# GpSimd's prologue subtractions tied to VectorE's, half of the rotation table copied on chip, and a new order of the first splits

### What is the reference?

```python
q = rope((x @ w_q.T).reshape(b, s, H, HD)); k = rope((x @ w_k.T).reshape(b, s, H, HD))
v = (x @ w_v.T).reshape(b, s, H, HD)                   # b=16, s=512, H=16, HD=16
att = softmax(einsum('bqhd,bkhd->bhqk', q, k) / sqrt(HD))
x = layernorm(x + einsum('bhqk,bkhd->bqhd', att, v).reshape(b, s, 256) @ w_o.T)
h = relu(einsum('btd,ndh->nbth', x, W_enc) + b_enc)    # 8 encoders of width 64
recon = einsum('nbth,nhd->nbtd', h, W_dec) + b_dec
a = argmin over n of mean((recon - x) ** 2)            # one adapter per sequence
mid = relu(x @ W_down[a] + b_down[a])
x = layernorm(x + x @ W_base + b_base + mid @ W_up[a] + b_up[a])
# rope: out_r = tr*cos - ti*sin, out_i = tr*sin + ti*cos
```

### Which lines change?

Five things are done. The cosine and sine tables are loaded for 64 partitions each, with a semaphore each, and ScalarE copies them to the other 64 (the two halves are equal). GpSimd's subtractions of the weights' remainders wait for steps of VectorE's turning, the one of the value weights is cut in two, and its stores for projection 0 are spread between them. TensorE's first value product waits for both pieces. VectorE takes `leave(1)` ahead of two products of projection 2, and `low_part(1)` ahead of the last. ScalarE copies the first two pieces of projection 3 ahead of the rounding of projection 2.

```diff
@@ SyncE
-            sp.dma_start(cos, cosT).then_inc(trig_in, 16)
-            sp.dma_start(sin, sinT).then_inc(trig_in, 16)
+            for k, w in enumerate((cosT, sinT)):
+                sp.dma_start(trig[0:64, k, :], w[0:64, :]).then_inc(trig_in[k], 16)
@@ GpSimd
-            for k, (w, whole) in enumerate(((wq, wq_raw), (wk, wk_raw))):
+            def low_qk(k, w, whole):
                 pool.wait_ge(wqkhi_st, k + 1)
                 low(w[:, LO, :, tok(1)], whole[:, :, tok(1)], w[:, HI, :, tok(1)], wqklo_st)
-            stack(pool, 0, POOL_ROWS[0], pool_stack_in)
-            pool.wait_ge(whi_st, 1)
-            low(wv[:, LO], wv_raw, wv[:, HI], wvlo_st)
+            def low_v(c):
+                pool.wait_ge(whi_st, 1)
+                low(wv[:, LO, c], wv_raw[:, c], wv[:, HI, c], wvlo_st)
+            pool.wait_ge(turn_st[0], 3)
+            low_qk(0, wq, wq_raw)
+            stack(pool, 0, POOL_ROWS[0][0:1], pool_stack_in)
+            pool.wait_ge(left_st[0], 1)
+            low_qk(1, wk, wk_raw)
+            pool.wait_ge(left_st[0], 2)
+            low_v(0)
+            stack(pool, 0, POOL_ROWS[0][1:2], pool_stack_in)
+            pool.wait_ge(turn_st[1], 3)
+            low_v(1)
+            stack(pool, 0, POOL_ROWS[0][2:3], pool_stack_in)
             stack(pool, 1, POOL_ROWS[1], pool_stack_in)
-            pool.wait_ge(trig_in, 16 * 2)
+            for k in range(2):
+                pool.wait_ge(trig_in[k], 16)
+            pool.wait_ge(trig_st, 2)
             rotate(POOL_ROPE[0])
@@ ScalarE
             high_x(0)
+            for k in range(2):
+                act.wait_ge(trig_in[k], 16)
+                copy(trig[64:P, k, :], trig[0:64, k, :]).then_inc(trig_st, 1)
...
             middle_part(1)
+            store_qk(3, 0)
+            store_qk(3, 1)
             high_part(2)
-            for piece in range(3):
-                store_qk(3, piece)
+            store_qk(3, 2)
             middle_part(2)
@@ VectorE
             split(1, wk, wk_raw, 0)
-            dve.wait_ge(trig_in, 16 * 2)
-            for piece in range(4):
+            dve.wait_ge(trig_in[0], 16)
+            dve.wait_ge(trig_st, 1)
+            turn(0, 0)
+            dve.wait_ge(trig_in[1], 16)
+            dve.wait_ge(trig_st, 2)
+            for piece in range(1, 4):
                 turn(0, piece)
...
             turn(1, 3)
-            for piece in range(3):
+            turn(2, 0)
+            leave(1)
+            for piece in range(1, 3):
                 turn(2, piece)
-            leave(1)
+            low_part(1)
             turn(2, 3)
-            low_part(1)
             leave(2)
@@ TensorE, first value product
-                    pe.wait_ge(wvlo_st, 1)
+                    pe.wait_ge(wvlo_st, EC)
```

More of the change, by code:

```diff
@@ L277, in build @@
         x_in = [[sem(f"x_in{b}{c}") for c in range(EC)] for b in range(B)]
-        trig_in = sem("trig_in")
+        trig_in = [sem(f"trig_in{k}") for k in range(2)]
+        trig_st = sem("trig_st")
         const_in = sem("const_in")
```

### Where does the old version spend its time?

One profiled execution on the slowest core, in us unless ns is written; L12 is line 12 of the kernel. 1 busy time (PEld: TensorE's weight loads), 2 busy tenths in 40 slices (PEclk: granted clock), 3 DMA queues, 4 the chain that ended last, 5 costly groups with the idle time before them and its releaser, 6 DMA issues.

```text
span 219.1 us, 4232 instructions; the slowest of 8 cores (217.2 to 219.1 us)
## 1 busy us (share of the span) xinstructions
PE 195.5 (89%) x1564; PEld 129.8 (59%) x1564; DVE 143.2 (65%) x325; ACT 121.6 (56%) x261; POOL 63.7 (29%) x76
## 2 busy tenths in 40 slices
PE   7779786799997898998999999899998999999990
PEld 2456454276543444554578655477867646999870
DVE  3596994657769668878862988975674450356355
ACT  4036371489888879756564655747447488203110
POOL 2081857784578664511000000100000110011003
PEclk9969998579999999997999999999999999999998
DMA  4934576200266342266000000000000001000102
GB/s 141 271 105 149 117 190 206 75 1 1 51 167 196 104 114 75 56 179 108 2 3 0 0 6 0 0 4 1 0 4 1 3 15 36 0 0 4 48 0 96
DMA packets 16344, 13.86 MB, mean 63 GB/s; under 512 B 3666, under 2 KB 14867, under 8 KB 16259
## 3 DMA queue, kind: packets, MB, share of 16 engines
q1 hardware_dynamic: 16132, 13.14, 21.8%
q0 software_dynamic: 192, 0.46, 0.7%
HBM read 6.12 MB, written 1.05 MB: 33 GB/s over the span
## 4 chain that ended last, share of the span: by engine, by line
PE 60%; DVE 15%; ACT 8%; POOL 7%; issue 5%; DMA 3%; SPq 1%; DVEq 0%; ACTq 0%; POOLq 0%
PE work L1058 23%; PE ps_o L1058 14%; PE ps_s L1058 11%; PE ps_m L1058 9%; DVE mx L804 5%; DMA trig<-sinT 3%; ACT pr L572 3%; ACT turning L565 2%; DVE x L881 1%; ACT parts L565 1%; POOL turning L514 1%; POOL turning L516 1%; POOL turning L513 1%; POOL xt L488 1%; PE work L1176 1%
## 5 line engine op out<-in xcount | busy, mean ns | idle before, releaser
L804 DVE TENSOR_REDUCE mx<-ps_m 128x1 f32<-128x512 f32 x128 | 84.9, 686 | 34.7 <-PE ps_m L1058 33.6
L572 ACT ACTIVATE pr<-ps_s 128x512 f32<-128x512 f32 x128 | 74.6, 599 | 39.6 <-PE ps_s L1058 38.4
L1058 PE MATMUL ps_m<-ks,qs 96*128 96x512 bf16 x128 | 51.5, 404 | 6.1 <-DVE mx L804 3.5
L1058 PE MATMUL ps_s<-qs,ks 98*128 98x256 bf16 x256 | 50.7, 282 | 3.8 <-ACT pr L572 3.3
L525 POOL TENSOR_TENSOR rstd<-ve,mhalf 128x1 f32<-128x1 f32 x16 | 8.5, 549 | 113.5 <-DVE ve L876 113.5
L1058 PEld LDWEIGHTS ps_s<-qs,ks 98*128 98x128 bf16 x256 | 18.2, 100 | 24.8 <-ACT pr L572 12.2
L1058 PE MATMUL ps_o<-pr,vs 128*17 128x256 f32 x512 | 30.7, 380 | 0.0
L1058 PE MATMUL work<-xt,wqkv 128*128 128x512 f32 (+1 forms) x60 | 26.0, 507 | 3.4 <-POOL wqkv L488 1.9
L1058 PEld LDWEIGHTS ps_m<-ks,qs 96*128 96x128 bf16 x128 | 12.8, 101 | 17.2 <-DVE mx L804 12.4
L1058 PEld LDWEIGHTS ps_o<-pr,vs 128*17 128x17 f32 x512 | 13.4, 97 | 14.2 <-issue 4.6
L565 ACT ACTIVATE parts<-turning 128x512 bf16<-128x512 f32 (+1 forms) x20 | 10.8, 545 | 19.4 <-POOL turning L516 11.8
(11 more groups left out here) (132 smaller groups left out, 247.0 us busy)
## 6 DMA issues: line engine op xcount, KB each, us to landing
ks<-parts SPq DMA_DIRECT2D x22, 128.0 KB, 2.4
qs<-parts SPq DMA_DIRECT2D x12, 128.0 KB, 2.3
qs<-parts SPq DMA_DIRECT2D x21, 64.0 KB, 2.0
xraw<-xT SPq DMA_DIRECT2D x4, 256.0 KB, 3.9
x<-x SPq DMA_DIRECT2D x1, 1024.0 KB, 6.7
out<-x SPq DMA_DIRECT2D x4, 256.0 KB, 2.2
turning<-wup SPq DMA_DIRECT2D x1, 520.0 KB
x<-decT SPq DMA_DIRECT2D x1, 512.0 KB, 7.7
```

The lines of the kernel that those rows point to most:

```text
L572: nc.scalar.activation(pr[:, i % PR_RING, k % 2, 2 * (k // 2):2 * (k // 2) + 2, :], ps_s[:, k % 2, :, :], ACT.Exp, scale=float(HD) ** -0.5 ...
L804: nc.vector.tensor_reduce(mx[:, h // HC, k % 2, h % HC:h % HC + 1], ps_m[:, k % 2, :], AX_X, ALU.max).then_inc(mx_st, 1)
L1058: return nc.tensor.matmul(dst, lhsT, rhs, start=first, stop=last, skip_group_check=True)
```

### What were the times without the change?

| | |
|---|---|
| median of 3 runs | 220.77 us (219.68 to 221.04) |
| profiled execution, its time | 220.9 us |
| its span on the slowest core (others) | 219.1 us (217.2 to 219.1) |
| granted TensorE clock, by core | 0.95 to 0.98 of full |
| TensorE busy | 195.5 us, 89% |
| VectorE busy | 143.2 us, 65% |
| ScalarE busy | 121.6 us, 56% |
| GpSimd busy | 63.7 us, 29% |

### What happened to the run time?

Change in run time: -0.43%.

The changed kernel takes 219.96 us (median of 20 runs, 219.09 to 221.35) where the kernel before, on the same chips, took 221.07: a ratio of 0.9957, 95% interval 0.9937 to 0.9976. The two medians are 1.11 us apart; by the ratio it is 0.95 us less, with 0.5 to 1.4 us in the interval.

What follows compares the result with a forecast made beforehand. Before the first row maxima, VectorE's chain was taken to bound the kernel. Keys stored 1.5 us sooner, first maxima 0.9 us sooner and a lasting lead gave 0.9 to 1.5 us off, likeliest 1.2: 219.6 us, range 218.4 to 220.9.

Steps and rivals of the forecast that it cites:

- the first maxima: First row maxima on TensorE, held by value products and filler: from 22.81 to 21.9 us, 0.9 us sooner.
- the second keys: Turning of the second keys on GpSimd, from 21.93 us: starts about 1.5 us sooner, shortening the second head group's wait.
- the halved table loads: Sine load halves but a ScalarE copy of about 0.6 us follows: VectorE starts 0 to 1 us sooner, say 0.4.
- The slow sum: VectorE's sum of the first keys' halves, 1.44 us beside GpSimd's subtraction, 0.69 without: 0.7 us off.
- The last store of the first keys: The first keys' last piece is stored some 1.5 us sooner, from VectorE's earlier start, faster sum and new order.
- the keys' subtraction ahead of the query products: On VectorE, it passes two query products of 0.42 us; with ScalarE's copy between, 0.4 us is counted.
- The lead should last: After the second group of heads the order is unchanged, so the lead lasts: 0.9 to 1.5 us off in sum.
- The strongest way to be wrong: GpSimd's waits delay weights' remainders to TensorE by a microsecond; filler and first maxima at 23.1 us, time 221.3 us.

### Why the prediction held, and where one of its steps missed

Forecast was a small gain, 219.6 us in a range of 218.4 to 220.9: 0.9 us sooner at the first maxima, up to 1.5 us at the second keys, and a lead that then lasts. Measured were 219.96 us and a ratio of 0.9957 (0.9937 to 0.9976), 0.95 us. The size and the sign hold. The step that carries the lead from the first maxima to the end does not.

**The main cause is the halved table loads.** With the halved cosine and sine loads and ScalarE's two copies alone in the kernel before, the ratio is 0.9964 (0.9941 to 0.9987). With all the rest and whole tables it is 1.0009 (0.9985 to 1.0033). The mean span of a core says the same: 0.6 us less with the halved tables alone, 0.2 us less with all the rest, 1.0 us less with both. The two tables together are 256 KB shorter, and they stand in SyncE's queue ahead of the second half of the query and key weights. So two things come forward (middle of the eight cores): VectorE's second product of the rotation, from 9.55 to 8.87 us, and ScalarE's rounding of the second weights, from 10.08 to 8.66 us. The prediction counted the first, as 0.4 us where it is 0.7, and not the second. The second counts too: with whole tables the second product still started at 9.07 us, only 0.2 us later than in the changed kernel, as each table now has its own semaphore, but the weights were rounded at 9.92 and VectorE's sum of the keys started at 14.18 us, where it was 13.66 in the changed kernel and 14.29 before.

**The slow sum: rightly read, but about half of it only moved.** The prediction took 0.7 us off the sum of the keys, as GpSimd would no longer work beside it. It went from 1.35 to 0.69 us in the middle of the cores. The sum has both inputs in SBUF and is slow while GpSimd subtracts in SBUF: 1.43 us in the two other kernels with GpSimd's old order, 0.69 us in all with the new one. The Trainium skill says so in "SBUF — State Buffer", section "Who interferes with whom": a VectorE instruction with two SBUF inputs contends with a GpSimd instruction that reads SBUF. By that rule, the traces agree. But GpSimd's subtractions for the second weights now stand beside two earlier steps of VectorE with two SBUF inputs, and these take 0.63 and 0.66 us in all eight cores, where they took 0.41 and 0.43 with the halved tables alone. From the second product to the sum VectorE needs 4.79 us where it needed 4.42. In time the part is not settled: with GpSimd's order alone put back the ratio is 0.9975 (0.9953 to 0.9998), which overlaps that of the changed kernel, and with this part kept and the whole tables back there is no gain.

**The last store of the first keys: the total right, its terms off.** Forecast 1.5 us sooner, it was issued 1.6 us sooner (19.03 to 17.40). The halved tables give 0.78 of that (counted as 0.4); the new order on VectorE and ScalarE, with the keys' subtraction ahead of the query products, 0.34 (counted as 0.4); GpSimd's new order 0.51 (counted as 0.7). That is the sequence in which the runs can be put, and the terms need not be the same in another.

**The first maxima: underestimated.** Forecast 0.9 us sooner, held by the values and the filler; they were 1.47 us sooner (22.90 to 21.43). They do stand directly behind the filler now. The products of the values started 0.33 us sooner, as assumed (15.68 to 15.35), but the filler ended 0.57 us sooner (21.73 to 21.16), where 0.3 had been counted, and the first maxima start right at its end, where the forecast left 0.1 us between.

**"The lead should last": the step that missed.** Of 1.47 us at the first maxima, 0.97 us is left at the second group of heads (34.29 to 33.32) and about 1.0 us in the mean span of a core (217.9 to 216.9). With four more filler products the first maxima came 1.0 us later and the kernel took no longer: a ratio of 0.9935 (0.9912 to 0.9959). So the start of the first maxima doesn't set the time. What the kernel waits for next is the stored second keys: in the middle of the cores the second group's first reduction starts 0.50 us after the last of their six stores has landed, in every kernel run. TensorE's wait ahead of it grew from 0.89 to 1.73 us. Their turning on GpSimd starts 1.3 us sooner (forecast 1.5), but their last store is issued only 0.65 us sooner, behind the stores of the second queries, the next inputs and the row of ones. The sum came out by luck: the second group happened to move by about as much as had been forecast for the first.

**What of that loss is open.** Issuing the stores sooner was not the cure. With two of the six given to GpSimd, the last was issued 1.4 us sooner, but from there to the first maximum of the second group it took 5.67 instead of 3.51 us, and the ratio was 1.0024 (1.0005 to 1.0044). The Trainium skill has it in "DMA: Bandwidth & Descriptors", section "Rules for kernel authors", that spreading transfers over issuing engines only saves issue time, as all run on the same 16 DMA engines. By that rule, the trace agrees: the issue came sooner, the landing did not. Which of the neighbours slowed the landing, the 1 MB of weights right behind or GpSimd's own queue, wasn't told apart. Nor does the second group's start alone set the end. With four more filler products it was 0.5 us later than in the changed kernel, and the time was not longer. With the two stores on GpSimd it was 0.3 us sooner than before the change and the mean core 0.65 us shorter, and yet the slowest core was 0.5 us longer. What the slowest cores have in common is in the last section.

**The strongest way to be wrong did not decide it.** It was said that GpSimd's new waits could hand the weights' remainders to TensorE too late and end the filler 1 us later. The filler ended at 21.16 instead of 21.73 us. The effect is there all the same: with the halved tables alone the values start at 14.46 and the filler ends at 20.45 us, so the new orders on GpSimd, VectorE and ScalarE hold TensorE back 0.7 us and the earlier tables hide it. With GpSimd's order alone put back the filler ended at 21.50, since TensorE then waited for VectorE between the values; so GpSimd's waits are not all of it. The price set for this case, 221.3 us, was a little high as well: first maxima at 23.1 instead of 22.81 us are 0.3 us, which gives 221.1.

### What carries over to other kernels?

Where several loads stand in one queue ahead of the first work, bytes taken off one of them bring all behind it forward; look which of those is waited for, not only at the one that was cut. Before a lead at one wait is summed into the time, find the next wait behind it and ask what releases that one: delaying the first on purpose, with a few dummy products, shows in one run whether it is on the path. Judge a small change by all cores: here the slowest core's page showed 0.2 us where the middle of the dies had moved by 1. But look at the slowest cores over many runs as well, since the metric is theirs: with two stores moved, the mean core gained and the slowest lost.

### What did the runs show of the hardware?

A store of 128 KB was issued by SyncE in about 0.6 us, but among the stores of the second keys at least one took 1.3 to 2.2 us, in every kernel and on every core (at 27.27 us for 2.05 us before, at 24.98 us for 2.06 us after, in the profiled cores). It wasn't tried what makes it long.

In some cores TensorE's clock fell during the wait ahead of the second group. In the profiled core of the changed kernel TensorE stood from 31.00 to 33.90 us, and the granted clock was 0.5 of full speed (1.2 of 2.4 GHz) for 13.7 us from 33.2 us on. Its first row maximum of the second group took 0.58 us where it took 0.38 before, when the clock fell at 36.5 us only, for 10.2 us. The windows, changed kernel (us, busy us and count by engine, PEclk, DMA share, GB/s):

```profile
32.00:33.00 1.00, 0.00 (x0) 0.00 (x0) 0.00 (x0) 0.00 (x0) 0.92 (x3) 1.00 0.95 324
33.00:34.00 1.00, 0.10 (x1) 0.11 (x2) 0.00 (x0) 0.28 (x1) 0.68 (x1) 0.62 1.07 350
34.00:35.00 1.00, 1.00 (x6) 0.71 (x5) 0.48 (x1) 0.22 (x2) 0.67 (x1) 0.50 0.98 225
```

In the middle of the eight cores the low clock between 26 and 60 us lasts 10.2 us in every kernel run here, so it doesn't explain the difference between their mean cores. The slowest cores are another matter. Of the 64 cores in the eight profiled executions, five had the clock fall during this wait: one in the changed kernel, two with whole tables, one with GpSimd's order put back, one with two stores on GpSimd, and none in the kernel before, with the halved tables alone, with four more filler products or with ScalarE's order put back. In all five the low stretch lasts 13.7 us, and they are the longest cores of their executions, with spans of 218.8 to 220.1 us. That fits the two kernels whose slowest core got longer while the mean one got shorter. No run changed this alone, so it isn't shown as their cause.
